# Token rows read in quarters and turned by a block transpose on VectorE; expert weights in 8 KB pieces

## The chip, the cores and the metric

The kernel runs on 1 core of one Trainium2 chip. Times are device microseconds (us) of one execution. The core has TensorE (matmuls, with the load of the stationary operand shown apart as PEld), VectorE (DVE), ScalarE (ACT), GpSimd (POOL) and SyncE (SP), which here only issues transfers; the transfers run on 16 DMA engines.

## The reference

One layer of a vision tower on 16 images of 96x96x3: patches are projected to 256 channels, a class token is put ahead, which gives 16 x 37 = 592 tokens; then causal attention with 16 heads; then a mixture of 8 experts, each token going to the one that scores highest. All float32. The part that the change touches is the last:

```python
gates = jax.nn.softmax(logits, axis=1)
idx = jnp.argmax(gates, axis=1)                 # one of E = 8 experts for each token
scores = jnp.take_along_axis(gates, idx[:, None], axis=1)
h = jax.nn.gelu(jnp.einsum('td,edf->etf', x, w1) + b1[:, None, :], approximate=False)   # w1: 8 x 256 x 1024
y = jnp.einsum('etf,efd->etd', h, w2) + b2[:, None, :]                                  # w2: 8 x 1024 x 256
out = jnp.take_along_axis(y, idx[None, :, None], axis=0)[0] * scores
```

## The kernel before

The kernel writes every engine's instructions out by hand, with semaphores between them. Patches, norms, attention and the routing take the first 69 us. The rest is the expert stage.

**Tiles of tokens.** Each expert gets a tile of up to CAP = 112 slots. After the routing GpSimd writes ("spreads") each token's row to its slot in an HBM scratch tensor `slot_scratch`, 1024 rows apart per expert. A row is 640 floats (2560 B): 256 of the residual, 256 of the normalised token, its id, its score, padding. Early on the first 112 rows of each expert are cleared from a tile `nil`. SyncE waits for all five spreads and then reads the rows of each expert t back (`load_rows`, L367), one transfer of 112 rows per expert, in the order 2, 3, 0, 1, 4, 5, 6, 7, one row per partition. For experts 0 and 1 (ONCHIP = 2) the turned tile is made on the chip (`dispatch`), so they need the row only for the residual, the score and the id.

**What an expert does.** `hidden(t)` multiplies w1 with the turned tile `xt` (channels on partitions, 2 x 128 channels, 112 slots as columns) into PSUM: 64 records of TensorE. ScalarE applies gelu. `down(t)` multiplies with w2: 32 records. VectorE's `result(t)` adds bias, score and residual, and GpSimd scatters the 112 rows to the output (`scatter`). For the last expert `down_halves` and `last_result` do that in two halves.

**Turning the rows.** For experts 2 to 7 TensorE turns the rows with four matmuls against the identity (`turn_rows`, 8 records, L819), and VectorE copies the result from PSUM to `xt` (`rows_turned`, L1126). On TensorE turn 2 stands in the middle of down(1), turn 3 after down(1), and turn t + 1 between hidden(t) and down(t - 1) for t from 3. The order there is: hidden(0), hidden(1), down(0), down(1), hidden(2), hidden(3), down(2), hidden(4), down(3) and so on to hidden(7), down(6), down_halves(7). On VectorE the order is rows_turned(2), rows_turned(3), result(0), result(1), and then rows_turned(t + 1), result(t - 1) for t from 3. hidden(t) waits for `xt_ready` of its tile, `down(t)` for `y_ready` of tile t - 2.

**Weights.** A ring of RING = 4 buffers holds the experts' weights. w1[t] and w2[t] are 1 MB each. SyncE loads experts 0 to 2 from about 42 us on, expert 3 from 60 us on. Experts 4 to 7 follow the row reads in the same queue, each after a wait for `y_ps`, the end of down(t - 4). In HBM, w1 is read as two pieces of 4 KB per partition, w2 as eight pieces of 1 KB.

**Value rows.** The values of the attention go through HBM too: they are read back (L354) for each half of the batch by three copies of 32 rows and three of 5 rows, each row as eight pieces of 1 KB, and meanwhile 256 KB of the second half are stored (L348).

With these inputs no expert overflows its 112 slots; the branches for that case are not taken.

Of the kernel before, what the change touches and what calls it, by code (L numbers as in the profile page):

```python
# [44 lines left out]
CAP = 112  # L45
HALVES = ((0, 64), (64, CAP))
# [13 lines left out]
ROW = 2 * D + 128  # L60
# [69 lines left out]
def vit_tower(nc, embed_in, places_in, b_proj, w_qkv, b_qk, b_v, w_out, w_out_t, b_out, b_out_c, wg, w_red_t, w1, b1, w2, b2,  # L130
              cf_d, cb_d, iota_d, out):
    ctx = ExitStack()
    with ctx:
# [75 lines left out]
        hz = sb("hz", [P, NT, ROW])  # L209
# [5 lines left out]
        hz_id = hz[:, :, :].bitcast(U32)[:, :, 2 * D]  # L215
        hz_score = hz[:, :, 2 * D + 1]
# [38 lines left out]
        xt = late(2 * KD * CAP).rearrange("p (b k n) -> p b k n", b=2, k=KD)  # L255
        yout = pos[:, 0:2, :]
        hsum = sb("hsum", [P, 2, D])

        def row_of(t):
            r = t % E  # L260
            return rows[0:CAP, r, :] if r < RING else more[0:CAP, r - RING, :]
# [5 lines left out]
        vrow = hz[:, :, 0:D]  # L267
        v3 = [w[0:GS, RING - 1, :, :].rearrange("p a b -> p (a b)").rearrange("p (b d) -> p b d", d=D)
# [16 lines left out]
        def o_bank(u):  # L285
# [13 lines left out]
            xt_ps xt_ready hidden_ps gelu_ready y_ps y_ready  # L299
# [8 lines left out]
        gathered = [sem(f"gathered{t}") for t in range(E)]  # L308

# [13 lines left out]
        def _(sp):  # L323
# [20 lines left out]
            sp.dma_start(of_expert[0:CAP, :, :], nil[0:CAP, :].unsqueeze(1).to_broadcast([CAP, E, ROW]))\  # L344
# [21 lines left out]
            def load_rows(t):  # L366
                sp.dma_start(row_of(t), of_expert[0:CAP, t, :]).then_inc(gathered[t], 16)  # L367

            sp.wait_ge(q["spread"], 16 * NT)
            for t in (*range(ONCHIP, RING), *range(ONCHIP), *range(RING, E)):  # L370
                load_rows(t)
            for t in range(RING, E):
                load_expert(t)
            sp.wait_ge(q["meta_ready"], 1)
            n = sp.value_load(meta[0:1, 2 * OVF:2 * OVF + 1], min_val=0, max_val=OVF)
            with sp.If(n > 0):
                for t in range(E):
                    sp.wait_ge(gathered[t], 16)
                for i in range(OVF):
                    sp.dma_start(of_expert[(i + 1) * CAP:(i + 2) * CAP, :, :], nil[0:CAP, :].unsqueeze(1).to_broadcast([CAP, E, ROW]))\  # L380
                      .then_inc(q["spill_cleared"], 16)
                sp.wait_ge(q["spread"], 16 * 2 * NT)
            for i in range(OVF):
                with sp.If(n > i):
                    e = sp.value_load(meta[0:1, i:i + 1], min_val=0, max_val=E - 1)
                    row = sp.value_load(meta[0:1, OVF + i:OVF + i + 1], min_val=0, max_val=(E + 1) * APART - CAP)
# [975 lines left out]
```

## Time and profile before

| | |
|---|---|
| time, median of 3 runs | 133.79 us (132.52 to 134.82) |
| the profiled execution | 133.56 us |
| its span, first to last instruction | 131.7 us |
| TensorE busy | 122.0 us |
| VectorE, ScalarE, GpSimd busy | 57.3, 47.8, 43.7 us |
| moved by DMA | 32.77 MB, mean 249 GB/s |

The span is what the profile shows; the time has 1.86 us around it. Busy time of TensorE is that of pipelined matmuls, so it tells when the engine had work, not that it was at its peak. The chain that ended last names, at each moment, the work that the end depended on. In the rows below "x8" is the number of records merged; an fp32 matmul leaves two records.

### The profile page before, as it was taken

What the parts mean: (1) busy time and instruction counts of PE and PEld (TensorE: products, weight loads), DVE (VectorE), ACT (ScalarE), POOL (GpSimd) and SP (SyncE); (2) the same over time, 40 slices, a digit from 0 to 9 for tenths busy, and PEclk for the clock granted to TensorE, in tenths of its full rate; (3) what the DMA queues carried; (4) which work ended last, traced back from release to release, by engine and by line L of the source; (5) the groups of instructions that cost most, each with busy time, mean ns of one, the idle gap of its engine ahead of it and who ended that gap; (6) DMA issues with size and microseconds to landing.
All of it is one profiled execution on the core that took longest, in us unless ns stands there. A gap on an engine that the chain in (4) does not pass through costs nothing.

```text
span 131.7 us, 3630 instructions
## 1 busy us (share of the span) xinstructions
PE 122.0 (93%) x1492; PEld 100.7 (76%) x1492; DVE 57.3 (43%) x181; ACT 47.8 (36%) x145; POOL 43.7 (33%) x59
## 2 busy tenths in 40 slices
PE   7959999999999999999998599999999999999970
PEld 2637888877667778797898399998798888888860
DVE  1230499670997858789867000160212121220320
ACT  0300002456575757564535182024515060606000
POOL 8800013590067049445857400022020201102052
PEclk9999999999999999999999999999999999999999
DMA  4999999149719999999999839999999998100011
GB/s 121 279 346 371 398 404 353 47 124 212 132 32 215 143 338 365 379 383 360 384 391 369 307 87 267 279 282 364 396 352 390 300 347 296 39 5 24 2 33 30
DMA packets 19698, 32.77 MB, mean 249 GB/s; under 512 B 1794, under 2 KB 13701, under 8 KB 19678
## 3 DMA queue, kind: packets, MB, share of 16 engines
q1 hardware_dynamic: 18126, 30.06, 71.6%
q0 software_dynamic: 784, 2.12, 4.4%
q10 hardware_dynamic: 768, 0.31, 0.9%
q8 instruction: 14, 0.23, 0.7%
q14 instruction: 6, 0.05, 0.1%
HBM read 27.41 MB, written 5.38 MB: 249 GB/s over the span
## 4 chain that ended last, share of the span: by engine, by line
PE 81%; DVE 5%; DMA 5%; issue 3%; POOL 1%; ACT 1%; SPq 1%; POOLq 0%; DVEq 0%
PE ps L838 20%; PE ps L854 18%; PE ps L548 9%; DMA early<-embed_in 5%; PE ps L695 5%; PE ps L609 4%; PE ps L708 4%; PE ps L739 4%; PE ps L602 3%; PE ps L677 3%; PE ps L702 2%; PE ps L819 2%; PE ps L808 2%; PE ps L635 2%; DVE wide L942 1%
## 5 line engine op out<-in xcount | busy, mean ns | idle before, releaser
L530 ACT ACTIVATE early<-ps,b1s 128x112 f32<-128x112 f32 x64 | 17.1, 358 | 33.6 <-PE ps L838 29.4
L838 PE MATMUL ps<-early,w1s 128*64 128x112 f32 x512 | 27.3, 260 | 2.1 <-issue 2.1
L838 PEld LDWEIGHTS ps<-early,w1s 128*64 128x64 f32 x512 | 25.6, 137 | 3.8 <-issue 3.4
L854 PE MATMUL ps<-w2s,early 128*64 128x256 f32 x224 | 25.6, 379 | 0.0
L854 PEld LDWEIGHTS ps<-w2s,early 128*64 128x64 f32 x224 | 18.2, 130 | 4.8
L548 PE MATMUL ps<-early 128*128 128x256 f32 x60 | 15.3, 408 | 1.7 <-DMA early<-embed_in 1.6
L548 PEld LDWEIGHTS ps<-early 128*128 128x128 f32 x60 | 11.5, 201 | 4.7 <-DMA early<-embed_in 3.2
L1126 DVE COPY early<-ps 128x224 f32<-128x224 f32 x6 | 2.4, 392 | 27.3 <-PE ps L819 27.3
L1271 POOL DMA_INDIRECT out<-pos,early x4 | 3.8, 943 | 27.6 <-DVE pos L1144 27.3
L609 PE MATMUL ps<-xnt,wqkv 128*128 128x296 f32 x32 | 9.1, 422 | 0.0
L1271 POOL DMA_INDIRECT out<-pos,wide x3 | 2.9, 979 | 17.5 <-DVE pos L1144 17.5
L955 DVE TENSOR_REDUCE negmax<-ps 101x16 f32<-101x592 f32 x8 | 6.2, 774 | 5.6 <-PE ps L635 5.5
L1196 POOL TENSOR_TENSOR rstd<-veps,cf 128x1 f32<-128x1 f32 x5 | 3.2, 632 | 16.0 <-DVE veps L903 16.0
L415 ACT ACTIVATE xnt<-ps 128x256 f32<-128x256 f32 x5 | 1.8, 382 | 17.5 <-PE ps L589 17.5
L695 PEld LDWEIGHTS ps<-vbd,probst 111*64 111x64 f32 (+1 forms) x192 | 6.1, 125 | 1.3 <-issue 0.9
L609 PEld LDWEIGHTS ps<-xnt,wqkv 128*128 128x128 f32 x32 | 5.8, 190 | 1.8 <-issue 0.2
L695 PE MATMUL ps<-vbd,probst 111*64 111x51 f32 (+2 forms) x192 | 6.7, 215 | 0.4
L452 ACT ACTIVATE probs<-probs 101x592 f32<-101x592 f32 x8 | 5.6, 698 | 3.0 <-DVE probs L959 2.9
L1224 POOL TENSOR_TENSOR vbd<-w1s,cf 111x512 f32<-111x512 f32 x4 | 4.1, 1056 | 7.6 <-DMA w1s<-v_scratch 7.6
L677 PE MATMUL ps<-cf,probs 101*111 101x101 f32 x48 | 6.2, 266 | 0.2 <-ACT probs L452 0.2
L484 ACT ACTIVATE probst<-ps 111x303 f32<-111x303 f32 x16 | 5.9, 427 | 1.3 <-PE ps L677 1.3
L959 DVE TENSOR_TENSOR probs<-ps,negmax 101x592 f32<-101x592 f32 x8 | 6.2, 774 | 0.3
(148 smaller groups left out, 178.1 us busy)
## 6 DMA issues: line engine op xcount, KB each, us to landing
w1s<-w SPq DMA_DIRECT2D x8, 1024.0 KB, 13.0
w2s<-w SPq DMA_DIRECT2D x8, 1024.0 KB, 13.8
early<-embed_in SPq DMA_DIRECT2D x5, 448.0 KB, 8.3
slot_scratch<-nil SPq DMA_DIRECT2D x1, 2240.0 KB, 14.9
early<-slot_scratch SPq DMA_DIRECT2D x4, 280.0 KB, 4.2
wide<-slot_scratch SPq DMA_DIRECT2D x4, 280.0 KB, 7.2
b2s<-b SPq DMA_DIRECT2D x4, 256.0 KB, 7.9
wqkv<-w_qkv SPq DMA_DIRECT2D x1, 768.0 KB, 11.7
```

The source lines that it names most:

```text
L452: nc.scalar.activation(probs[:, u % 2, 0:ALLS], probs[:, u % 2, 0:ALLS], ACT.Exp).then_inc(q["probs_ready"], 1)
L484: nc.scalar.activation(probst[:, u % 2, half * GH * ROWS:(half + 1) * GH * ROWS], ps[0:GS, BP + half, 0:GH * ROWS], ACT.Copy).then_inc(q[" ...
L530: nc.scalar.activation(gt[:, t % 2, f, :], ps[:, 2 * (t % 2) + f // 4, (f % 4) * CAP:(f % 4 + 1) * CAP], ACT.Gelu, bias=b1t[:, f:f + 1]).t ...
L548: return nc.tensor.matmul(ps[:, j, 0:D], emb[:, k, D + j * P:D + (j + 1) * P], emb[:, k, 0:D], start=(k == 0), stop=(k == KE - 1))
L609: m = nc.tensor.matmul(ps[:, QK_BANK[a][n], 0:HALF], wqkv[:, k, col:col + P], xnt[:, k, a * HALF:(a + 1) * HALF], start=(k == 0), stop=(k ...
L677: m = nc.tensor.transpose(ps[0:GS, BP + half, g * ROWS:(g + 1) * ROWS], probs[:, u % 2, at:at + GS], ident[0:ROWS, 0:ROWS])
L695: m = nc.tensor.matmul(ps[a * ROW_B:a * ROW_B + w, o_bank(u), g * GH * VW:g * GH * VW + n], probst[:, u % 2, at:at + w], vbd[:, col:col + ...
L838: m = nc.tensor.matmul(ps[a * ROW_B:(a + 1) * ROW_B, 2 * (t % 2) + f // 4, (f % 4) * CAP:(f % 4 + 1) * CAP], w1s[:, r, k, c:c + ROW_B], xt ...
L854: m = nc.tensor.matmul(ps[n0:n1, 4 + t % 2, 0:D], gt[:, t % 2, f, n0:n1], w2s[:, r, f, :], start=(f == 0), stop=(f == FT - 1))
L955: link(V.tensor_reduce(negmax[:, u % 2, :].rearrange("p (r h) -> p r h", r=2), s3, AX.X, ALU.max, negate=True))
L959: V.tensor_tensor(probs[:, u % 2, 0:ALLS].rearrange("p (r h s) -> p r h s", r=2, s=S), s3, negmax[:, u % 2, :].rearrange("p (r h) -> p r h ...
L1271: pool.indirect_dma_start(out, bass.IndirectOffsetOnAxis(row_of(t).bitcast(U32)[:, 2 * D:2 * D + 1], 0), yout[0:CAP, t % 2, :], None, boun ...
```

## The change

- A row in the scratch tensor is laid out anew: padding, score and id ahead (AHEAD = 128 floats), then residual, then the normalised token. Size and padding stay.
- The normalised part of a tile's rows is read on its own (`load_blocks`), for 128 slots: quarter b of the 256 channels goes to partitions 32b to 32b + 31, slot 4a + i to partition 32b + a, block i. The rest of the row that is needed (score, id, residual, 258 floats) is read by `load_rows`, for tiles from 2 on in the order (i, a), so that slot 4a + i comes to partition 28i + a.
- One VectorE transpose of 32x32 blocks per tile makes `xt` from the blocks. `turn_rows` and the PSUM copy go. `hidden` reads `xt` as four groups of 28 columns, 32 apart.
- The transpose puts channel 2p + k on partition p, so w1 is read as "(p k) f" for tiles from 2 on, 8 KB in one run per partition. w2 is laid out anew by the host, for all tiles, so that a partition's 8 KB are one run.
- 128 rows of each expert are cleared instead of 112.
- SyncE's order becomes: blocks 2, 3; rows 0, 1, 2, 3; weights 4; blocks 4, rows 4, blocks 5, rows 5; weights 5; blocks 6, rows 6, blocks 7, rows 7; weights 6; weights 7.

```diff
-ROW = 2 * D + 128
+AHEAD = 128
+ROW = AHEAD + 2 * D
...
+        def slots_of(t, k):
+            if t < ONCHIP:
+                return xt[:, t, k, 0:CAP]
+            return xt[:, t % 2, k, :].rearrange("p (i a) -> p i a", i=NQ)[:, :, 0:CA]
...
-                sp.dma_start(w1s[:, r, :, :], w1[t].rearrange("(k p) f -> p k f", p=P)).then_inc(loaded_w1[r], 16)
-                sp.dma_start(w2s[:, r, :, :], w2[t].rearrange("(k p) d -> p k d", p=P)).then_inc(loaded_w2[r], 16)
+                of_chunks = "(k p) f -> p k f" if t < ONCHIP else "(p k) f -> p k f"
+                sp.dma_start(w1s[:, r, :, :], w1[t].rearrange(of_chunks, p=P)).then_inc(loaded_w1[r], 16)
+                sp.dma_start(w2s[:, r, :, :], w2[t]).then_inc(loaded_w2[r], 16)
...
-            sp.dma_start(of_expert[0:CAP, :, :], nil[0:CAP, :].unsqueeze(1).to_broadcast([CAP, E, ROW]))\
+            sp.dma_start(of_expert[0:P, :, :], nil[:, :].unsqueeze(1).to_broadcast([P, E, ROW]))\
...
-            def load_rows(t):
-                sp.dma_start(row_of(t), of_expert[0:CAP, t, :]).then_inc(gathered[t], 16)
+            def load_blocks(t, slots):
+                sp.dma_start(blocks_of(t).rearrange("p (i n) -> p i n", i=NQ),
+                             slots[:, AHEAD + D:ROW].rearrange("s (b n) -> b s n", b=NQ)).then_inc(blocks_in[t % E], 16)
+
+            def load_rows(t, slots):
+                cols = slice(AHEAD - 2, AHEAD + D)
+                if t < ONCHIP:
+                    sp.dma_start(row_of(t)[:, cols], slots[0:CAP, cols]).then_inc(gathered[t], 16)
+                else:
+                    sp.dma_start(row_of(t)[:, cols], slots[0:CAP, cols].rearrange("(a i) n -> i a n", i=NQ))\
+                      .then_inc(gathered[t % E], 16)
 
             sp.wait_ge(q["spread"], 16 * NT)
-            for t in (*range(ONCHIP, RING), *range(ONCHIP), *range(RING, E)):
-                load_rows(t)
+            for t in range(ONCHIP, RING):
+                load_blocks(t, of_expert[0:P, t, :])
+            for t in range(RING):
+                load_rows(t, of_expert[0:P, t, :])
             for t in range(RING, E):
                 load_expert(t)
+                if t < RING + 2:
+                    for a in (2 * t - RING, 2 * t - RING + 1):
+                        load_blocks(a, of_expert[0:P, a, :])
+                        load_rows(a, of_expert[0:P, a, :])
...
-            def turn_rows(t):
-                pe.wait_ge(gathered[t % E], 16 * (t // E + 1))
...
-                                w1s[:, r, k, c:c + ROW_B], xt[:, t % 2, k, :], start=(k == 0), stop=(k == KD - 1))
+                                w1s[:, r, k, c:c + ROW_B], slots_of(t, k), start=(k == 0), stop=(k == KD - 1))
...
             def rows_turned(t):
-                dve.wait_ge(q["xt_ps"], t - ONCHIP + 1)
+                dve.wait_ge(blocks_in[t % E], 16 if t < E + ONCHIP else 32)
                 dve.wait_ge(q["hidden_ps"], 2 * (t - 1))
-                V.tensor_copy(xt[:, t % 2, :, :],
-                              ps[:, 6 + t % 2, 0:KD * CAP].rearrange("p (k n) -> p k n", k=KD))\
-                    .then_inc(q["xt_ready"], 1)
+                V.transpose(xt[:, t % 2, :, :].rearrange("p k (i a) -> p k i a", i=NQ),
+                            blocks_of(t).rearrange("p (i c k) -> p k i c", i=NQ, c=QB)).then_inc(q["xt_ready"], 1)
...
-        "w2": a["L0_ffn_w2"],
+        "w2": a["L0_ffn_w2"].reshape(E, FT, P, D).transpose(0, 2, 1, 3),
```

## Rows read from the trace of the kernel before

**Rows 1.** The page: TensorE, granted clock and DMA in 40 slices, chain.

```profile
PE 122.0 (93%) x1492; PEld 100.7 (76%) x1492; DVE 57.3 (43%) x181; ACT 47.8 (36%) x145; POOL 43.7 (33%) x59
...
PEclk9999999999999999999999999999999999999999
DMA  4999999149719999999999839999999998100011
...
PE 81%; DVE 5%; DMA 5%; issue 3%; POOL 1%; ACT 1%; SPq 1%; POOLq 0%; DVEq 0%
```

**Rows 2.** Chain that ended last, in order: start us, us, what, records merged.

```profile
33.45 0.77 DVE probs L959
...
71.75 0.42 issue
...
74.64 0.45 issue
...
90.53 0.24 issue
...
92.94 0.39 PE ps L819 x8
93.33 3.46 PE ps L854 x32
...
110.60 3.07 PE ps L838 x64
...
117.51 3.07 PE ps L838 x64
120.58 3.45 PE ps L854 x32
124.03 2.15 PE ps L808 x32
```

**Rows 3.** Timeline of SyncE's queue: start us, us of issuing, line, what.

```profile
10.00 2.01 SPq L344 DMA_DIRECT2D slot_scratch<-nil  x1
26.05 0.37 SPq L348 DMA_DIRECT2D v_scratch<-hz  x1
...
77.08 1.89 SPq L367 DMA_DIRECT2D early<-slot_scratch  x4
```

**Rows 4.** Timeline of VectorE: start us, us, what, idle before it and releaser.

```profile
68.76 0.27 DVE L1097 COPY early<-ps 128x112 f32<-128x112 f32 x1 [0.41 <-PE ps L739]
...
84.32 0.39 DVE L1126 COPY early<-ps 128x224 f32<-128x224 f32 x1 [12.08 <-PE ps L819]
...
107.18 0.39 DVE L1126 COPY early<-ps 128x224 f32<-128x224 f32 x1 [2.91 <-PE ps L819]
```

**Rows 5.** DMA in two windows of 1 us, from 66 and from 97 us.

```profile
DMA packets 130, 0.41 MB, mean 414 GB/s; under 512 B 9, under 2 KB 9, under 8 KB 130
...
DMA packets 325, 0.35 MB, mean 349 GB/s; under 512 B 2, under 2 KB 319, under 8 KB 325
```

**Rows 6.** Windows: busy us of each engine, clock, DMA share, GB/s; value rows.

```profile
31.00:34.00 3.00, 3.00 (x30) 2.12 (x29) 1.33 (x2) 0.73 (x2) 0.00 (x0) 1.00 1.15 185
...
35.00:36.00 1.00, 1.00 (x22) 0.79 (x14) 1.00 (x3) 1.00 (x3) 0.00 (x0) 1.00 0.33 64
36.00:37.00 1.00, 1.00 (x6) 0.72 (x5) 0.97 (x3) 1.00 (x3) 0.00 (x0) 1.00 0.14 34
```

**Rows 7.** Windows, columns as in rows 6; the token rows are read.

```profile
78.00:79.00 1.00, 1.00 (x19) 0.99 (x17) 0.00 (x0) 0.55 (x4) 0.00 (x0) 1.00 0.79 202
79.00:80.00 1.00, 1.00 (x13) 0.97 (x10) 0.00 (x0) 0.79 (x4) 0.00 (x0) 1.00 1.08 369
...
80.00:84.00 4.00, 4.00 (x45) 3.92 (x43) 0.00 (x0) 0.00 (x0) 0.00 (x0) 1.00 0.97 253
```

**Rows 8.** DMA issues: size of each, us from issue to landing.

```profile
slot_scratch<-nil SPq DMA_DIRECT2D x1, 2240.0 KB, 14.9
...
early<-slot_scratch SPq DMA_DIRECT2D x1, 280.0 KB, 3.0
```

More of the change, by code:

```diff
@@ L45 @@
 CAP = 112
+QB = 32
+NQ = P // QB
+CA = CAP // NQ
 HALVES = ((0, 64), (64, CAP))
@@ L254, in vit_tower, with buffer_of, blocks_of @@
         gt = late(2 * FT * CAP).rearrange("p (b f n) -> p b f n", b=2, f=FT)
-        xt = late(2 * KD * CAP).rearrange("p (b k n) -> p b k n", b=2, k=KD)
+        xt = late(2 * KD * P).rearrange("p (b k n) -> p b k n", b=2, k=KD)
         yout = pos[:, 0:2, :]
         hsum = sb("hsum", [P, 2, D])
+        def buffer_of(t):
+            r = t % E
+            return rows[:, r, :] if r < RING else more[:, r - RING, :]
         def row_of(t):
-            r = t % E
-            return rows[0:CAP, r, :] if r < RING else more[0:CAP, r - RING, :]
+            return buffer_of(t)[0:CAP, :]
+        def blocks_of(t):
+            return buffer_of(t)[:, AHEAD + D:ROW]
         w1s = sb("w1s", [P, RING, KD, F])
@@ L298, in vit_tower @@
             nil_ready slots_cleared ids_ready spread spill_cleared soon_ps soon0_ready soon1_ready count_ps count_ready hsum_ready
-            xt_ps xt_ready hidden_ps gelu_ready y_ps y_ready
+            xt_ready hidden_ps gelu_ready y_ps y_ready
             meta_ready half_ids half_ps half_ready half_out
@@ L308, in vit_tower @@
         gathered = [sem(f"gathered{t}") for t in range(E)]
+        blocks_in = [sem(f"blocks_in{t}") for t in range(E)]
         block = ctx.enter_context(nc.Block())
@@ L378, in _ @@
                     sp.wait_ge(gathered[t], 16)
+                for t in range(ONCHIP, E):
+                    sp.wait_ge(blocks_in[t], 16)
                 for i in range(OVF):
-                    sp.dma_start(of_expert[(i + 1) * CAP:(i + 2) * CAP, :, :], nil[0:CAP, :].unsqueeze(1).to_broadcast([CAP, E, ROW]))\
+                    sp.dma_start(of_expert[(i + 1) * P:(i + 2) * P, :, :], nil[:, :].unsqueeze(1).to_broadcast([P, E, ROW]))\
                       .then_inc(q["spill_cleared"], 16)
@@ L385, in _ @@
                     e = sp.value_load(meta[0:1, i:i + 1], min_val=0, max_val=E - 1)
[L386 removed]
+                    row = sp.value_load(meta[0:1, OVF + i:OVF + i + 1], min_val=0, max_val=(E + 1) * APART - P)
                     r = (E + i) % RING
@@ L397, in _ @@
                     sp.wait_ge(scattered[i % 2], 16 * (i // 2 + 1))
-                    sp.dma_start(row_of(E + i), slot_d[bass.ds(row, CAP), :]).then_inc(gathered[i], 16)
+                    load_blocks(E + i, slot_d[bass.ds(row, P), :])
+                    load_rows(E + i, slot_d[bass.ds(row, P), :])
             sp.wait_ge(scattered[0], 16 * E // 2)
@@ L810, in down_halves @@
                     m.then_inc(q["half_ps" if h == 0 else "y_ps"], 1)
-            def turn_rows(t):
-                pe.wait_ge(gathered[t % E], 16 * (t // E + 1))
-                if t >= ONCHIP + 2:
-                    pe.wait_ge(q["xt_ready"], t - ONCHIP - 1)
-                for k in range(KD):
-                    for a in range(2):
-                        c = D + k * P + a * ROW_B
-                        m = nc.tensor.matmul(ps[a * ROW_B:(a + 1) * ROW_B, 6 + t % 2, k * CAP:(k + 1) * CAP],
-                                             row_of(t)[:, c:c + ROW_B], ident[0:CAP, 0:CAP], start=True, stop=True)
-                m.then_inc(q["xt_ps"], 1)
             def hidden(t):
@@ L849, in down @@
                 for f in range(FT):
-                    if t == 1 and f == FT // 2:
-                        turn_rows(2)
                     pe.wait_ge(q["gelu_ready"], FT * t + f + 1)
@@ L861, in _ @@
             down(1)
-            turn_rows(3)
             hidden(2)
@@ L865, in _ @@
                 hidden(t)
-                if t + 1 < E:
-                    turn_rows(t + 1)
                 down(t - 1)
@@ L874, in _ @@
                     with pe.If(n > i):
-                        turn_rows(E + i)
                         hidden(E + i)
```

40 lines of the change are left out of this document (20 added, 20 removed).

## The prediction

> **What bounds the kernel now.** I read the page first: TensorE is busy 93% of a 131.7 us span and makes up 81% of the chain that ended last; the granted clock is at its full level (2.4 GHz) in all 40 slices [rows 1]. Then the chain in order of time, for the expert stage from about 78 us [rows 2]: pieces touch each other, TensorE runs with no idle time but one of 0.24 us, and every expert costs hidden 3.07, down 3.46 and one turn of its rows (`turn_rows`) 0.39 us. The profile of VectorE shows why nothing else matters there: it copies a turned tile in 0.39 us and sat idle 2.9 to 12 us before it [rows 4]. Then the DMA line of the page and SyncE's issues [rows 1, 3]: the 16 DMA engines are about fully busy from 79 to 111 us, but TensorE waits for no weight. So this stage is TensorE's, with the transfers close behind, and I have to cost both.
>
> **What is removed.** `turn_rows` runs six times (tiles 2 to 7), 48 records in all. 6 x 0.39 = 2.34 us [rows 2] leave a chain without gaps. With nothing else changed the span would be 131.7 - 2.34 = 129.4 us.
>
> **What replaces it on VectorE.** A block transpose of 128x256 instead of the copy of 128x224 (0.39 us, [rows 4]). The trace has no transpose; below, a copy of half the size took 0.27 us [rows 4], above, the softmax pass over 592 columns took 0.77 us [rows 2]. Take 0.4. It is hidden: between its copies VectorE idles 2.9 us or more, and xt of tile t+1 is made one tile early. Only when the rows land late does it lie on the path, once per tile. What queues behind its wait is `result` of an earlier tile, and behind that the scatter; they follow 0.5 us later and `down` wants them a whole tile later.
>
> **The weights in 8 KB pieces.** Costs from full windows: 1 KB pieces, 349 GB/s on 16 engines, 319 large packets in 1 us, so 16/319 = 50 ns each; mostly 4 KB pieces, 121 large packets of 3.4 KB, 132 ns each [rows 5]. A line through both gives 12 ns + 0.035 ns per byte (estimates from here on): 299 ns for 8 KB. An engine's share of a 1 MB tensor is 8 pieces, 2.4 us; w2 before took 64 x 50 = 3.2 us. That is 0.8 us less per w2 load, but no TensorE time hangs on it now: zero on the path. The strided second operand of hidden (4 groups of 28 columns) has as many columns as before: zero; above, the trace has no row for it, so rival 4 asks what it would eat. Clearing 128 instead of 112 rows moves 2560 instead of 2240 KB, 0.8 us more at about 400 GB/s; it landed at 10.0 + 14.9 = 24.9 us, and SyncE's next transfer starts only at 26.05 [rows 3, 8]: hidden, with 0.35 us left.
>
> **The row reads, the step on which all hangs.** Before: one read per tile, 112 rows of 2560 B, 7 pieces on each of 16 engines. After, per tile from 2 on: (a) a block read of 4 quarters x 128 slots, 512 pieces of 256 B, and (b) a row read ordered (i, a), 4 x 28 pieces of 1032 B. The outermost count on the source side is 4 in both. What does that do to the spread over engines? The trace has one case of a small outer count: the value rows are read by three copies of 32 rows (8 KB each in 1 KB pieces, 16 pieces per engine) and three of 5 rows (40 pieces each). After them 256 pieces are stored, 16 per engine. If the 5-row copies used all 16 engines, traffic would stop at once everywhere. Instead the share falls from 1.15 to 0.33 and 0.14 [rows 6]: 0.33 x 16 = 5.3 engines still work when the others are done, which is 5 engines with 3 x 8 = 24 pieces more each, about 75 ns x 24 = 1.8 us of tail. So a transfer spreads over as many engines as divide its outer count, and I expect (a) and (b) on 4 engines.
> The Trainium skill says the same as a rule ("DMA: Bandwidth & Descriptors", section on why a DMA increments its semaphore by 16): the largest count up to 16 that divides the slowest dimension of both sides, and the lowest-numbered engines take it. The trace agrees where it can, for a count of 5 (5.3 engines); for 4 it shows nothing. By that rule the sum is the one below; without it, that of the first rival.
>
> Price of a piece. 256 B: below, by the line, 21 ns. But reads of scratch are dearer than reads of weights: 1 KB pieces of the value rows went at 185 GB/s [rows 6], 88 ns each against 50, a factor of 1.8, and the rows of 2560 B at 253 GB/s [rows 7], 162 ns against 102, a factor of 1.6. 21 x 1.8 = 37; adding the difference of 38 instead gives 59; above, the whole 88. I take 35, since the nearest row is the scratch read scaled by size and fewer engines compete. A block read is then 128 x 35 = 4.5 us on its four engines (2.7 to 11.3). 1032 B: 48 by the line, 80 to 88 as the scratch read; I take 64, 28 x 64 = 1.8 us (1.35 to 2.5). Rows 0 and 1 keep 16 engines, 0.5 us each. An expert's weights are 2 x 2.4 = 4.8 us on every engine.
>
> **The sum on the four engines**, in the order in which SyncE issues. The first read of before was issued at 77.08; its 280 KB at 369 GB/s take 0.8 us and it landed after 3.0, at 80.1 [rows 3, 7, 8]; so traffic starts at about 78.2 and landing adds 1.1. Blocks 2, 3 end 87.2; rows 0, 1 88.1; rows 2, 3 91.7; weights 4 96.5; blocks 4 101.0; rows 4, blocks 5, rows 5 109.1; weights 5 113.9; blocks 6, rows 6, blocks 7, rows 7 126.5; w1 of expert 6 128.9, landed 130.0; the last w2 lands at 137.2. In one line: 78.2 + 6x4.5 + 1 + 6x1.8 + 5x2.4 + 1.1 = 130.0 to 130.1. The waits on y_ps before experts 4 to 7 are all met earlier than the four engines get there, so nothing lets them idle.
> TensorE: the two turns gone, hidden(2) starts at 85.6 (block 2 is turned by 84.2: in time), hidden(3) at 88.9, down(2) ends 95.4. hidden(4) waits for block 4 (102.1 + 0.4): stall 7.1. down(3) ends 109.0; hidden(5) waits for its w1 (112.6): 3.6. down(4) ends 119.1; hidden(6) waits for its w1 (130.0): 10.9. From there hidden, down, hidden, down, down_halves and the tail: 3.07 + 3.46 + 3.07 + 3.45 + 2.15 + 5.52 = 20.7 [rows 2]. Span 150.7; check: 131.7 - 2.3 + 21.6 = 151.0. The profiled execution took 133.56 for its span of 131.7, 1.86 around it, and stands 0.2 below the median of 133.79. 150.8 + 1.9 = **152.7 us**.
> Bounds, same sum: 21 ns and 1.35 us give hidden(6) at 116.2 and 138.8 us; 59 ns and 2.2 us give 149.6 and 172; 88 ns and 2.5 us give 175 and 198.
>
> **Rivals.** (1) The reads do spread over 16 engines (the two sides are re-cut so that 128 or 112 comes first). For it: nothing in this trace; against: the five busy engines of [rows 6]. Then a block read takes 1.1 us, the queue is lighter than before, TensorE has no gap: 129.4 + 1.9 = 131.2 us; 2% faster begins at 131.1. It decides as soon as block plus row read cost under 2.7 us on the busiest engine: hidden(6) could start at 110.60 - 5 x 0.39 = 108.65, and 78.2 + 1 + 12 + 1.1 are fixed. It may gain a little more: TensorE lost 1.83 us in five gaps of 0.29 to 0.45 from 71.8 to 75.1 (the first and the last stand in [rows 2]), while the spreads kept the DMA busy; w2 loads shorter by 0.8 us could end that sooner, at best 1 us: 130.2.
> (2) Four engines, but 256 B cost 10 ns (at 28 GB/s an engine needs 9 for the bytes): b + r = 2.6, no stall, again 131.2 us. Against: the 12 ns floor of the line. From 17 ns a piece it is over 2% slower.
> (3) Four engines and dear pieces, 60 to 88 ns, as the 1 KB reads of scratch: 173 to 198 us.
> (4) The change doesn't do what it says: hidden gets longer by its strided operand (0.05 us for each of 6 tiles eats little, 0.39 eats all), or bigger pieces delay the instructions in those five gaps. 133.6 us if all of the 2.34 is eaten.
>
> **Chances.** Forecast (21 to 60 ns on four engines) 0.63; (3) 0.12; (1) 0.17, of which 0.10 beyond 2%; (2) 0.05; (4) 0.03. A measurement of this kernel, 132.5 to 134.8 in three runs, can tell about 2% from no change. Slower by over 2%: 0.63 + 0.12 + 0.01 of (2) = 0.76. Within: 0.07 + 0.04 + 0.03 = 0.14. Faster: 0.10. The likeliest one's own range is 139 to 173; to leave out no more than 2 in 10 it goes down to 131 and up to 176.
>
> **What the profile after would show.** `turn_rows` gone and 48 records fewer: certain. Block reads landing 5 us or more after issue, DMA busy share near a quarter (0.25 to 0.4) with few GB/s in long stretches between 80 and 125 us, gaps of TensorE of 7, 4 and 11 us ahead of hidden(4), (5), (6), put down to VectorE's transpose or to w1s: the four engines. If instead DMA stays near 1.0 with 350 GB/s and TensorE has no gap after 78 us, the spread is 16 and I am wrong by the whole stall. If the gaps are there but half as long, only the 35 ns was off. If w1s is never what is waited for but the transposes are, the order in the queue matters more than its length.

## The result, and the profile after

| | before | after |
|---|---|---|
| time, median (10 runs each) | 133.94 us (132.10 to 135.28) | 139.79 us (138.10 to 141.09) |
| ratio | | 1.049, 95% interval 1.042 to 1.055 |
| profiled execution, its span | 133.56, 131.7 us | 140.01, 138.1 us |
| TensorE busy | 122.0 us | 122.5 us |
| moved by DMA | 32.77 MB | 32.49 MB |

The change costs 5.9 us between the medians. The ratio leaves out the executions more than 1.5% above the fastest of their kernel and the profiled ones, so it is not the 1.044 of the medians. The forecast was 152.7: slower is right, and so are the place and the mechanism, but the loss is a third of what was said.

The page of after: busy time, granted clock and DMA in 40 slices of 3.45 us, then the chain that ended last by engine and by line.

```profile
PE 122.5 (89%) x1444; PEld 99.9 (72%) x1444; DVE 57.6 (42%) x181; ACT 48.1 (35%) x145; POOL 43.8 (32%) x59
...
PEclk9999999999999999999999999999999995599998
DMA  4999997388399999999772359624962799700001
...
PE 55%; SPq 21%; DMA 11%; DVE 5%; issue 3%; POOL 1%; ACT 1%; POOLq 0%; DVEq 0%
SPq L393 16%; PE ps L862 12%; PE ps L876 8%; DMA early<-embed_in 6%; DMA w1s<-w 5%; PE ps L584 5%; PE ps L731 5%; PE ps L645 4%; PE ps L744 4%; PE ps L775 4%; PE ps L638 3%; PE ps L713 3%; PE ps L738 2%; SPq L385 2%; PE ps L843 2%
```

Against [rows 1]: 48 records of TensorE are gone, which are the six turns. TensorE's share of the chain fell from 81 to 55%, and SyncE, 1% before, has 21%, most of it at L393, the row read. The DMA row has holes of 2 to 5 near 76, 92 and 105 us, where before had a single slice of 3. And the clock has two slices at half from 114 to 121 us, which before had nowhere.

TensorE's timeline from hidden(3) on (start us, us, line, operation, records; in brackets the idle time before it and what ended it). L862 is hidden, L876 down, L843 down_halves.

```profile
83.62 6.37 PE L862 MATMUL ps<-early,w1s 128*64 128x112 f32 x127
...
94.03 3.29 PE L862 MATMUL ps<-early,w1s 128*64 128x112 f32 x64 [0.49 <-issue]
97.12 3.65 PE L876 MATMUL ps<-w2s,early 128*64 128x256 f32 x32
101.33 3.29 PE L862 MATMUL ps<-early,w1s 128*64 128x112 f32 x64 [0.56 <-DMA w1s<-w]
104.45 3.62 PE L876 MATMUL ps<-w2s,early 128*64 128x256 f32 x32
114.25 6.16 PE L862 MATMUL ps<-early,w1s 128*64 128x112 f32 x64 [6.18 <-DMA w1s<-w]
120.25 3.62 PE L876 MATMUL ps<-w2s,early 128*64 128x256 f32 x32
123.70 3.23 PE L862 MATMUL ps<-early,w1s 128*64 128x112 f32 x64
126.77 3.62 PE L876 MATMUL ps<-w2s,early 128*64 128x256 f32 x32
```

The three gaps are ahead of the three tiles that were named, hidden(4), (5) and (6), at 0.5, 0.6 and 6.2 us. The last one waits for w1 of expert 6, and the 64 records after it take 6.16 us in place of 3.3. From the start of hidden(2) to the end of the span it is 138.1 - 83.6 = 54.5 us, and it was 131.7 - 86.1 = 45.6. The 8.9 more are 7.2 of gaps and 2.9 of slow matmuls, less 1.6 for the four turns that stood in that stretch, and 0.4 of small differences. hidden(2) itself starts 2.5 earlier, 0.8 by the two other turns and 1.7 because this execution was ahead from its first transfers on (the clearing was issued at 8.00 us, against 10.00 in [rows 3]); that makes the 6.4 by which the span grew.

SyncE's queue (start us, us of issuing). L385 is the block read, L393 the row read on the new order, L391 that of rows 0 and 1, L357 and L358 the weights.

```profile
74.32 1.81 SPq L385 DMA_DIRECT2D early<-slot_scratch  x2
...
81.41 0.58 SPq L385 DMA_DIRECT2D wide<-slot_scratch  x1
82.03 9.21 SPq L393 DMA_DIRECT2D wide<-slot_scratch  x1
...
96.22 7.39 SPq L393 DMA_DIRECT2D wide<-slot_scratch  x1
...
107.20 0.47 SPq L357 DMA_DIRECT2D w1s<-w  x1
```

In [rows 3] the reads were handed over in about 0.47 us each. Here one row read holds SyncE for 9.21 us and another for 7.39. The row read itself is small. By its place what it waits for is room in the queues, since the weights of an expert and a block read are in front of it; this is read from the order and not tested.

Windows (busy us of PE, PEld, DVE, ACT, POOL with counts, then granted clock, DMA share, GB/s): a block read alone, the weights of expert 6, and hidden(6) with its weights still coming. Then the packets of the first window.

```profile
77.00:78.00 1.00, 1.00 (x13) 0.85 (x11) 0.00 (x0) 0.92 (x4) 0.00 (x0) 1.00 0.32 73
...
112.00:113.00 1.00, 0.00 (x0) 0.00 (x0) 0.00 (x0) 0.00 (x0) 0.00 (x0) 1.00 1.02 418
113.00:114.00 1.00, 0.00 (x0) 0.00 (x0) 0.00 (x0) 0.00 (x0) 0.00 (x0) 0.69 1.01 417
114.00:115.00 1.00, 0.75 (x8) 0.75 (x10) 0.00 (x0) 0.00 (x0) 0.00 (x0) 0.50 1.02 415
```

```profile
DMA packets 284, 0.07 MB, mean 73 GB/s; under 512 B 284, under 2 KB 284, under 8 KB 284
```

A block read occupies 0.32 of the DMA time and moves 73 GB/s where weights get 418. A share of 0.32 would be 5 engines, but the profile counts 18 ns for each of these pieces, and they overlap. The records behind this window say four. The start times of its 284 pieces fall into four interleaved sequences of 71, each with steps of 14 or 15 ns (the first: 77.000, 77.015, 77.029, 77.043 us). And the semaphore of each block read, and of each row read of tiles 2 to 7, rises once soon after the issue and then four times as the data lands, while that of the rows of tile 0 or 1 rises sixteen times. 284 pieces of 256 B in 1 us on four engines are 71 each, **14.1 ns a piece**. The prediction had 35.

VectorE's transposes, by place of the source (partitions x elements, count, busy us, mean ns, idle before).

```profile
L1144 DVE STREAM_TRANSPOSE early<-wide 128x256 f32<-128x256 f32 x4 | 1.8, 446 | 17.0 <-DMA wide<-slot_scratch 17.0
L1144 DVE STREAM_TRANSPOSE early<-early 128x256 f32<-128x256 f32 x2 | 0.9, 446 | 9.7 <-DMA early<-slot_scratch 9.7
```

0.45 us each, 0.4 forecast, and always waiting for the block read before it.

### The profile page after: what moved, and what is told of

Its sections match the earlier page's. It is cut to its first block, busy times and chain, and to the rows that moved or that the text cites. A ratio compares the mean times of both kernels' runs of the same rounds, so it can differ in the third digit from the quotient of the medians.

```text
span 138.1 us, 3535 instructions
## 1 busy us (share of the span) xinstructions
PE 122.5 (89%) x1444; PEld 99.9 (72%) x1444; DVE 57.6 (42%) x181; ACT 48.1 (35%) x145; POOL 43.8 (32%) x59
## 2 busy tenths in 40 slices
DMA packets 14913, 32.49 MB, mean 235 GB/s; under 512 B 4813, under 2 KB 9430, under 8 KB 13102
## 4 chain that ended last, share of the span: by engine, by line
PE 55%; SPq 21%; DMA 11%; DVE 5%; issue 3%; POOL 1%; ACT 1%; POOLq 0%; DVEq 0%
SPq L393 16%; PE ps L862 12%; PE ps L876 8%; DMA early<-embed_in 6%; DMA w1s<-w 5%; PE ps L584 5%; PE ps L731 5%; PE ps L645 4%; PE ps L744 4%; PE ps L775 4%; PE ps L638 3%; PE ps L713 3%; PE ps L738 2%; SPq L385 2%; PE ps L843 2%
## 5 line engine op out<-in xcount | busy, mean ns | idle before, releaser
L862 PE MATMUL ps<-early,w1s 128*64 128x112 f32 x512 | 30.2, 277 | 9.1 <-DMA w1s<-w 6.7
L862 PEld LDWEIGHTS ps<-early,w1s 128*64 128x64 f32 x512 | 28.2, 148 | 11.8 <-DMA w1s<-w 7.7
L566 ACT ACTIVATE early<-ps,b1s 128x112 f32<-128x112 f32 x64 | 17.3, 357 | 41.5 <-PE ps L862 37.3
L876 PE MATMUL ps<-w2s,early 128*64 128x256 f32 x224 | 25.5, 379 | 0.0
L876 PEld LDWEIGHTS ps<-w2s,early 128*64 128x64 f32 x224 | 17.9, 131 | 5.4
L584 PE MATMUL ps<-early 128*128 128x256 f32 x60 | 14.6, 394 | 0.5 <-DMA early<-embed_in 0.4
L1161 DVE SCALAR_TENSOR_TENSOR pos<-ps,wide,hsum 112x256 f32<-112x256 f32 x3 | 1.5, 484 | 20.4 <-issue 20.4
L1144 DVE STREAM_TRANSPOSE early<-wide 128x256 f32<-128x256 f32 x4 | 1.8, 446 | 17.0 <-DMA wide<-slot_scratch 17.0
L1214 POOL TENSOR_TENSOR rstd<-veps,cf 128x1 f32<-128x1 f32 x5 | 3.2, 633 | 14.1 <-DVE veps L921 14.1
L451 ACT ACTIVATE xnt<-ps 128x256 f32<-128x256 f32 x5 | 1.7, 382 | 16.4 <-PE ps L625 16.4
```

What stands on the lines that cost most here:

```text
L566: nc.scalar.activation(gt[:, t % 2, f, :], ps[:, 2 * (t % 2) + f // 4, (f % 4) * CAP:(f % 4 + 1) * CAP], ACT.Gelu, bias=b1t[:, f:f + 1]).t ...
L584: return nc.tensor.matmul(ps[:, j, 0:D], emb[:, k, D + j * P:D + (j + 1) * P], emb[:, k, 0:D], start=(k == 0), stop=(k == KE - 1))
L862: m = nc.tensor.matmul(ps[a * ROW_B:(a + 1) * ROW_B, 2 * (t % 2) + f // 4, (f % 4) * CAP:(f % 4 + 1) * CAP], w1s[:, r, k, c:c + ROW_B], sl ...
L876: m = nc.tensor.matmul(ps[n0:n1, 4 + t % 2, 0:D], gt[:, t % 2, f, n0:n1], w2s[:, r, f, :], start=(f == 0), stop=(f == FT - 1))
```

## The experiments

Three theories stood at the start. **A**: the block and row reads run on four engines, and since all transfers pass through one queue the weights wait behind them. **B**: what costs is the small size of the pieces, wherever they run. **C**: it is the order, weights of expert 4 ahead of the reads of tiles 4 and 5. (The expectation of the first run uses C for something else, SyncE's handing over of the additional copies.) Apart from these, the slow hidden(6) asked for a test of its own. In each diff "-" is the changed kernel unless something else is said.

### Both reads cut into quarters by hand

```diff
-                sp.dma_start(blocks_of(t).rearrange("p (i n) -> p i n", i=NQ),
-                             slots[:, AHEAD + D:ROW].rearrange("s (b n) -> b s n", b=NQ))
+                n = D // NQ
+                for b in range(NQ):
+                    sp.dma_start(blocks_of(t)[b * QB:(b + 1) * QB, :].rearrange("p (i n) -> p i n", i=NQ),
+                                 slots[:, AHEAD + D + b * n:AHEAD + D + (b + 1) * n])
...
-                    sp.dma_start(row_of(t)[:, cols], slots[0:CAP, cols].rearrange("(a i) n -> i a n", i=NQ))
+                    by_i = slots[0:CAP, cols].rearrange("(a i) n -> i a n", i=NQ)
+                    for i in range(NQ):
+                        sp.dma_start(row_of(t)[i * CA:(i + 1) * CA, cols], by_i[i])
```

> Only the cut of the reads changes: each block read is issued as 4 copies (one per quarter, 32 partitions), each row read of tiles 2 to 7 as 4 copies of 28 rows. Same bytes, same 256 B and 1032 B pieces, same order. Theory A (the stalls come from reads confined to 4 of 16 DMA engines): no TensorE gap ahead of hidden(4) to hidden(7), block read landing within 3 us, span 131.7 - 2.3 = 129.4, so about 131 us, 2% under the kernel before. Theory B (the small 256 B pieces themselves are the cost, however they are spread): the gaps stay, 139 us. Theory C (SyncE's hand-over is the cost): 16 issues per pair of tiles more, at 0.45 us each, so the weights of expert 5 are issued later than 91 us and the time stays above 134.

Measured: 138.12 us (135.47 to 139.37), ratio to the kernel before on the same chip 1.039 (1.028 to 1.050). SyncE's first block reads, its issue of the w1 of expert 5 and, below them, the packets from 79 to 80 us:

```profile
74.79 5.82 SPq L387 DMA_DIRECT2D early<-slot_scratch  x8
...
96.80 0.37 SPq L357 DMA_DIRECT2D w1s<-w  x1
```

```profile
DMA packets 250, 0.06 MB, mean 56 GB/s; under 512 B 250, under 2 KB 250, under 8 KB 250
```

Theory A in its simple form missed: with the reads spread, at most about 1% came back, and the intervals (1.028 to 1.050 here, 1.042 to 1.055 for the changed kernel) leave open whether anything did. What came is the third outcome of the expectation, the hand-over: the weights of expert 5 are issued at 96.80 us, later than 91, and the time is above 134. Eight copies of 128 pieces take SyncE 5.82 us, 0.73 each, and at best 250 pieces a microsecond go out in that time, less than the 284 of the four engines. With eight copies per tile in place of two SyncE was issuing nearly all the time.

### Only the block read in quarters

The first half of that diff alone.

> Only the block reads are issued as 4 copies, the row reads keep their outer count of 4. Theory A: the row reads cost 28 pieces of about 36 ns = 1.0 us on 4 engines per tile, the block reads 2.0 before; two thirds of the load on the four engines goes, the sum for w1 of expert 6 falls by about 12 us, below the point of 108.65 from which TensorE has no stall: about 131 us again. Theory B: 139 us.

Measured: 134.78 us (134.40 to 135.31), ratio 1.012 (1.003 to 1.021).

```profile
96.28 3.29 PE L864 MATMUL ps<-early,w1s 128*64 128x112 f32 x64 [1.57 <-issue]
...
111.56 3.29 PE L864 MATMUL ps<-early,w1s 128*64 128x112 f32 x64 [2.02 <-DMA w1s<-w]
```

Three quarters of the loss are gone; the time lies between the 131 and the 139 that the theories gave. The gaps are 3.6 us in place of 7.2, the last is 2.0 in place of 6.2, and hidden(6) after it takes 3.29, so that the 2.9 us of slow matmuls are gone too. So A has a large part: the same 256 B pieces at no higher rate, but off the four engines, let the weights through. It also shows what cutting the row read did in the run before: 138.12 against 134.78 on the same chip. That run's profile is of its fastest execution (135.47, granted clock 0.999) and shows 1 us of the difference. The three that the ratio rests on took 137.9 to 139.4 us with mean granted clocks of 0.958 to 0.979, which is 6 to 12 us at half clock in each (an estimate: twice the missing share, times the span). So a good part of the rest is clock, lost as in the slow hidden(6) above, and the one execution without that loss stands at 1.016 (135.47 against 133.38); no profile shows after which gap it was lost.

### The reads of all tiles ahead of the weights

```diff
+            for a in range(RING, E):
+                load_blocks(a, of_expert[0:P, a, :])
+                load_rows(a, of_expert[0:P, a, :])
             for t in range(RING, E):
                 load_expert(t)
-                if t < RING + 2:
-                    for a in (2 * t - RING, 2 * t - RING + 1):
-                        load_blocks(a, of_expert[0:P, a, :])
-                        load_rows(a, of_expert[0:P, a, :])
```

> The kernel after with one change: all block and row reads of tiles 2 to 7 are issued ahead of the weights of experts 4 to 7, as the rows were in the kernel before. If the order does not matter and only the sum of work on the four engines does (theory A as predicted), w1 of expert 6 lands at the same 114 us and the time is 139 to 140 us. If alternating costs by itself (theory C: SyncE blocks for 9.2 and 7.4 us on a row read while twelve engines run dry), hidden(4) waits until about 99 us for its weights and nothing waits after it: span 133 to 136, so 134 to 138 us.

Measured: 141.57 us (140.05 to 142.95), ratio 1.065 (1.053 to 1.077).

```profile
102.18 5.29 PE L861 MATMUL ps<-early,w1s 128*64 128x112 f32 x64 [8.23 <-DMA w1s<-w]
107.31 3.62 PE L875 MATMUL ps<-w2s,early 128*64 128x256 f32 x32
110.76 3.23 PE L861 MATMUL ps<-early,w1s 128*64 128x112 f32 x64
```

SyncE in that kernel, with nothing but reads queued:

```profile
80.46 0.54 SPq L385 DMA_DIRECT2D wide<-slot_scratch  x1
...
84.60 0.54 SPq L385 DMA_DIRECT2D wide<-slot_scratch  x1
...
88.59 0.54 SPq L385 DMA_DIRECT2D wide<-slot_scratch  x1
...
92.25 0.54 SPq L385 DMA_DIRECT2D wide<-slot_scratch  x1
...
95.71 0.47 SPq L357 DMA_DIRECT2D w1s<-w  x1
```

C fell, though the time is above what either theory had (139 to 140 and 134 to 138): the order moves the wait from hidden(6) to hidden(4), 8.2 us in place of 7.2 in all. It isn't quite without effect: w1 of expert 6 landed at 112.1 us, by its semaphore, where A had it unchanged at 114. Nothing waited for it there. The row of starts gives a price as well. Four tiles take 80.46 to 95.71, 3.8 us for one block read and one row read. The prediction had 6.3.

### Matmuls that do nothing in the gap

24 matmuls of constants ahead of hidden(6), whose result nobody reads.

```diff
+                if t == 6:
+                    for _ in range(24):
+                        nc.tensor.matmul(ps[:, BZ, :], one.to_broadcast([P, P]), one.to_broadcast([P, 2 * D]), start=True, stop=True)
```

> The kernel after plus 24 matmuls without a use (bf16, 512 columns, into a free PSUM bank) ahead of TensorE's wait for w1 of expert 6; they fill about 5 of the 6.3 us of that gap. If the half clock (1.2 GHz) under which hidden(6) took 6.16 instead of 3.1 us follows from TensorE having been idle before, the clock stays full and the end comes 3.0 us sooner, about 136.8 us. If it has another cause, 139.8 us.

Measured: 138.48 us (137.12 to 139.07), ratio 1.037 (1.024 to 1.049).

```profile
109.53 5.20 PE L851 MATMUL ps<-const-bfloat16-1.0 128*128 128x512 bf16 x23 [0.16 <-issue]
115.75 3.29 PE L865 MATMUL ps<-early,w1s 128*64 128x112 f32 x64 [1.03 <-DMA w1s<-w]
```

The granted clock is 1.00 over the whole span, and hidden(6) takes 3.29 us again. So the 6.16 us were the clock's: in the changed kernel it went to 0.69 in the last microsecond of a gap of 6.18 us and stood at 0.50, which is 1.2 GHz, until past 119 us. In this profile the reads were also issued 1.3 us later (75.60 against 74.32), so its span, 136.8, is only 1.3 lower. The ratio of 1.037 against 1.049 is 1.6 us; its interval holds a gain of 2.9 and, at its edge, none, so it is the profile that shows the gain.

### w2 alone, twice

The kernel before, with w2 in pieces of 8 KB and nothing else.

```diff
-                sp.dma_start(w2s[:, r, :, :], w2[t].rearrange("(k p) d -> p k d", p=P))
+                sp.dma_start(w2s[:, r, :, :], w2[t])
...
-        "w2": a["L0_ffn_w2"],
+        "w2": a["L0_ffn_w2"].reshape(E, FT, P, D).transpose(0, 2, 1, 3),
```

> The kernel before with one part of the change alone: w2 laid out so that a partition reads 8 KB in one run. As predicted: w2 loads finish sooner, TensorE does not wait for weights, so the time stays within 1% of before (133.4 us), at best 1 us less if the last loads leave the spreads and the start of the expert stage sooner. Rival: the long pieces hold up other traffic and cost 1 us or more.

Measured: 133.76 us (132.82 to 134.74), ratio 1.012 (1.005 to 1.018), though its span of 131.0 is shorter than the 131.7 of before. So the same kernel was measured once more.

> The kernel before with the new layout of w2 alone, the same kernel as in the earlier run of that change, once more. A real cost of about 1.1% comes again: ratio 1.011, 135.1 where the kernel before takes 133.6, and the profiled execution's own time lies 1 us or more over that of before. A difference of that session gives a ratio within 0.5% of 1.

Measured: 133.37 us (132.29 to 135.20, 12 runs), ratio 1.005 (1.001 to 1.008), span 131.1. By itself the layout saves nothing and may cost half a per cent. Neither profile shows where: the expert stage of TensorE is as before. The clocks on record show a part of it. Five of these twelve executions have a mean granted clock of 0.986 or 0.987, against one of the seventeen of the kernel before beside them, and the other seven have a median of 132.75 us against 132.60 for its other sixteen. A mean of 0.987 is one stretch of 3.4 us at half clock, such as the profile of the next run has from 73.65 to 77.06 us. Why it would come more often with this layout stays open, and so does whether it does: these are few executions. In all it is 0.5 or 1.2 of the 4.9 per cent that are lost.

### The block read twice

A second copy of each block read, into token rows that are no longer needed, and the transpose waits for both.

```diff
+                sp.dma_start(token_rows[:, t % 5, (t % E) // 5 * D:((t % E) // 5 + 1) * D].rearrange("p (i n) -> p i n", i=NQ),
+                             slots[:, AHEAD + D:ROW].rearrange("s (b n) -> b s n", b=NQ)).then_inc(blocks_in[t % E], 16)
```

> The kernel after with every block read issued twice, the second copy into spent token rows (which only the overflow branch, not taken here, would read again). If the time is set by a queue of work served in order by four engines, with 14.1 to 15 ns per 256 B piece as measured alone, each repeat adds 128 x 14.1 = 1.8 to 1.95 us to the chain up to w1 of expert 6: 6 x 1.9 = 11.5 us, span 149.6, about 151 us. With the 35 ns of the prediction it would be 27 us more. If the reads were hidden and something else set the time, less than 3 us more.

Measured: 152.61 us (150.52 to 153.99), ratio 1.144 (1.132 to 1.155).

```profile
102.32 5.92 PE L864 MATMUL ps<-early,w1s 128*64 128x112 f32 x64 [6.70 <-issue]
...
127.79 5.16 PE L864 MATMUL ps<-early,w1s 128*64 128x112 f32 x64 [9.45 <-DMA w1s<-w]
```

Six more block reads cost 12.8 us between the medians, 2.1 each, where 151 us was expected and 27 us more with the 35 ns of the prediction. From the profiles: hidden(6) starts 127.79 - 114.25 = 13.5 later, of which 2.1 are a later start of the reads (76.39 against 74.32); 11.5 / 6 = 1.9 us, or 15 ns for each of 128 pieces an engine. This is the queue that the prediction summed, in series, with a price of 1.9 in place of 4.5.

### All reads over 16 engines, each in few copies

The slots are dealt out differently: slot 32i + a goes to block i, so the transposed tile comes out in the natural order. Then the rows can be read by one copy of 112 rows, and hidden reads 112 columns in one run.

```diff
+                n = D // NQ
+                for b in range(NQ):
+                    sp.dma_start(blocks_of(t)[b * QB:(b + 1) * QB, :].rearrange("p (i n) -> p i n", i=NQ),
+                                 slots[:, AHEAD + D + b * n:AHEAD + D + (b + 1) * n].rearrange("(i a) n -> a i n", i=NQ))
...
-                    sp.dma_start(row_of(t)[:, cols], slots[0:CAP, cols].rearrange("(a i) n -> i a n", i=NQ))
+                    sp.dma_start(row_of(t)[:, cols], slots[0:CAP, cols])
...
-            return xt[:, t % 2, k, :].rearrange("p (i a) -> p i a", i=NQ)[:, :, 0:CA]
+            return xt[:, t % 2, k, 0:CAP]
```

> The block reads as 4 copies, one per quarter, each with its 32 partitions outermost and slot 32i + a in block i, so that the slots keep their order; then the row read is one copy of 112 rows (7 pieces on each of 16 engines instead of 28 on 4) and hidden reads 112 columns in one run. Against e2_blocks_split (134.8 us) only the row reads change. If the 1.4 us per tile that the row reads hold four engines are what is left, the gaps of 1.6 us ahead of hidden(4) and 2.0 ahead of hidden(6) go: 131 us. If what is left is SyncE's handing over (0.65 to 0.75 us for each copy of 128 pieces, 2.6 to 3 us per tile in which little else is moved), it stays at 134 to 135 us.

Measured: 131.24 us (129.50 to 132.00, 9 runs), ratio 0.984 (0.979 to 0.989).

```profile
95.02 3.29 PE L862 MATMUL ps<-early,w1s 128*64 128x112 f32 x64 [0.38 <-issue]
...
108.08 3.27 PE L862 MATMUL ps<-early,w1s 128*64 128x112 f32 x64
```

```profile
75.63 4.39 SPq L385 DMA_DIRECT2D early<-slot_scratch  x8
...
82.88 3.11 SPq L385 DMA_DIRECT2D wide<-slot_scratch  x4
86.04 0.68 SPq L394 DMA_DIRECT2D wide<-slot_scratch  x1
```

With the reads of tile 4 and 5 waiting in the queue behind weights, the packets from 89 to 90 us:

```profile
DMA packets 557, 0.31 MB, mean 313 GB/s; under 512 B 491, under 2 KB 531, under 8 KB 542
```

B fell here. The pieces are the same 512 of 256 B a tile, and the kernel is faster than before by about what the six turns cost; one gap of 0.38 us is left after 78 us. A in its full form holds: what hurts is that four engines have the whole of the two reads, since a weight tensor is complete only when its slowest engine is. (The operand of hidden changed too, but takes 3.07 us from the start of hidden to that of down in both forms.) The row read, up to 9.21 us of SyncE in the changed kernel, is handed over in 0.68. And once copies have piled up, the spread does buy speed: 416 of the 491 small packets above are pieces of 256 B, against 284 a microsecond on four engines.

### The same, with the weights between blocks and rows

```diff
             for t in range(RING, E):
+                load_blocks(t, of_expert[0:P, t, :])
                 load_expert(t)
-                if t < RING + 2:
-                    for a in (2 * t - RING, 2 * t - RING + 1):
-                        load_blocks(a, of_expert[0:P, a, :])
-                        load_rows(a, of_expert[0:P, a, :])
+                load_rows(t, of_expert[0:P, t, :])
```

> e7_natural with the issues for tiles 4 to 7 reordered: blocks(t), weights(t), rows(t) for each t, instead of the weights of one expert and then blocks and rows of two tiles. Blocks 4 then no longer stand behind 2 MB of weights: the gap ahead of hidden(4) goes (1.6 us). w1 of expert 6 has two block reads less ahead of it than in e7 only by one tile's (2.6 to 3 us), so the gap of 2.0 us ahead of hidden(6) goes too: 131 us, 2% below before. If the sum of the handing over is what counts, w1 of expert 7 is then the late one: 133 to 134 us.

Measured: 130.39 us (129.56 to 131.21), ratio 0.985 (0.978 to 0.992). TensorE has no gap at all from 74.25 us on and the span is 128.0. The step from 131.24 is too small for the intervals to tell.

### And with w2 as it was

The last kernel, with w2 read in pieces of 1 KB again.

> The natural-order kernel with the block read in four copies over 16 engines, order blocks, weights, rows of one expert, but with w2 laid out and read as in the kernel before (eight pieces of 1 KB per partition instead of one of 8 KB). The change of w2 on its own had cost 1.1% (0.5 to 1.8). If the 8 KB pieces of w2 cost something by themselves, this one is 1 to 1.5 us faster than the natural-order kernel, so 129.0 on the chip where that took 130.4 (ratio 0.975). If that 1.1% was a difference of builds or chips and not of the pieces, the ratio is 0.985 again; if the larger pieces help now that the block reads crowd the queue, it is 1 us or more slower (0.993 and up), since w2 costs 0.8 us more per expert on each DMA engine while TensorE has no gap to spare: a gap ahead of hidden(4) or hidden(6) would show.

Measured: 129.95 us (129.85 to 131.50, 5 runs), ratio 0.983 (0.977 to 0.989), not to be told from 0.985. One trace of the dearer w2 is there, ahead of hidden(7):

```profile
114.28 3.29 PE L860 MATMUL ps<-early,w1s 128*64 128x112 f32 x64 [0.74 <-DMA w1s<-w]
```

The 0.74 us is the size of the forecast saving of 0.8 per w2, and it is the whole difference of the spans (128.7 against 128.0). In this kernel the layout of w2 makes no difference that these runs can tell.

The steps in one place, as ratios to the kernel before on the same chip:

| block read | row read (tiles 2 to 7) | ratio | 95% |
|---|---|---|---|
| 1 copy, four engines | 1 copy, four engines | 1.049 | 1.042 to 1.055 |
| 1 copy, four engines, twice | 1 copy, four engines | 1.144 | 1.132 to 1.155 |
| 4 copies | 4 copies of 28 rows | 1.039 | 1.028 to 1.050 |
| 4 copies | 1 copy, four engines | 1.012 | 1.003 to 1.021 |
| 4 copies, natural slots | 1 copy of 112 rows | 0.984 | 0.979 to 0.989 |

## Why the prediction was right in kind and wrong in size

**The turns: right.** 48 records fewer, and once nothing else is in the way the kernel gains 2.1 us of the 2.34.

**The transpose, the strided operand, the larger clearing: right.** 0.45 us for 0.4, behind idle time. From the start of hidden(7) to that of down(6) it is 126.77 - 123.70 = 3.07 us with the strided operand, as in [rows 2] with the other. So rival 4 has nothing. The clearing landed at 24.0 us and SyncE's next transfer was issued at 24.3: hidden, with the 0.3 left that was forecast.

**Four engines: right**, and shown, by the four sequences of pieces and the four landings of each read, and by the step from 1.049 to 0.984 when the spread is changed and the pieces stay. The rule of the Trainium skill that the prediction weighed ("DMA: Bandwidth & Descriptors", section on why a DMA increments its semaphore by 16) says four for an outer count of 4; the trace agrees, with 73 GB/s against 418 for the weights.

**The price of a 256 B piece: the step that failed.** The prediction said "I take 35", with 21 as the lower end and summed it six times. It is 14.1 ns in the window of the block read and 15 from the doubled read, below even that end. Two steps made it so.

The larger, 14 of the 21 ns, is the factor of 1.6 to 1.8 for reads of scratch. It came from windows [rows 6, 7] in which all 16 engines were busy (shares of 1.15 and 0.97), and the block reads of the same scratch, with four engines at work, show none of it. Already in the kernel before, scratch was not the reason: the packet records behind [rows 6] have a median of 46 ns a piece for the value rows from 29.5 to 31 us, and of 94 ns for the same kind from 31 to 34. What lengthened them there isn't shown.

The smaller, 7 ns, is the line through two full windows [rows 5], which gave 12 ns for no bytes at all. For 1032 B it holds (48 by the line; measured on four engines, 45 to 53), but 256 B is a quarter of its smallest point, and there it was half too high. Rival 2 was turned down by that 12 ns, called a floor.

The prediction's own reading of such a case, "If the gaps are there but half as long, only the 35 ns was off", is roughly what happened, with gaps a third as long. The measured time lies just inside the likeliest case's own range, 139 to 173, at its low edge, and that is luck: it is there only by the loss of clock, which the prediction didn't have.

The Trainium skill has an account of this price in the same page, section "Why small descriptors are slow (HBM only)": 256 B are 8 beats of 32 B and each packet adds about 3 cycles, and 32 B of metadata go with each. At the 850 MHz of the page's section "Specifications", 11 cycles are 12.9 ns and 12, with a beat for the metadata, 14.1 (an estimate from that page); the trace agrees, at 14.1. By it a block read is 1.8 us, and it should have stood in the prediction as a rival.

**The row read: right.** 1.8 us forecast. Pieces of 1032 B run at 38 to 44 per half microsecond on the four engines, 45 to 53 ns, but with the thin stretches between two reads a tile's pair takes 3.8 us, which leaves 1.9 for the row read. That it came out near is partly chance: the prediction had 64 ns a piece and no thin stretches.

**The sum: right in form.** With the measured prices: traffic from 76.3 (forecast 78.2; the spreads landed 2.8 us earlier in this execution, at 74.3 against 77.1 in [rows 3], and the first block read ran at half rate for a microsecond), then 6 x 1.95 + 0.9 + 6 x 1.85 + 5 x 2.5 + 1.1 = 37.3 gives 113.6 for w1 of expert 6. It landed at 114.2. Of the 16.4 us between 130.0 and 113.6, the block reads are 15.3, the start 1.9, and rows and weights -0.8. So one term carries the miss. The row reads' 1.85 is the rest of the measured pair, so the sum checks the form and not each price. Of the 2.8 us, 1.7 are the head start named above. For the rest, the last spread landed 2.8 us after GpSimd issued it, in place of 3.9; in seven of the eight other profiles with the new rows it took 2.8 to 3.2 (4.5 in that of the doubled read), and 4.6 and 4.9 in the two with the old rows and the new w2. The cause of that stays open. Of the prediction's bounds, two don't come out of its own sum: 59 ns and 2.2 us give 150.8 and 173.4, for 149.6 and 172, and 21 ns and 1.35 us give 116.5, for 116.2; nothing rests on the difference.

**The stalls: right places, wrong sizes.** 0.5, 0.6 and 6.2 us for 7.1, 3.6 and 10.9. They are differences between two times of 100 us, so a block read of 2 in place of 4.5 takes the first two away and leaves the third: five tiles' worth of reads and four experts' weights are summed by then.

**The clock: missed.** The 20.7 us from hidden(6) to the end were rows at the full clock. They became 138.1 - 114.25 = 23.9, since hidden(6) took 6.16 us after its gap. With the forecast gaps of 7 and 11 us this would have been there twice, as the doubled read shows (5.92 and 5.16). It went against the miss in the price and hid a part of it: without it the changed kernel would be at about 139.8 - 2.9 = 136.9, 2% slower and below the range of 139 to 173.

**The rivals.** Rival 1 (16 engines, 131.2) is not what the change does, but the kernel with natural slots is that rival, at 131.24 and on the mechanism named, TensorE with one gap of 0.38 us. That the time agrees to 0.1 us is chance: on that chip the kernel before took 132.63, and 0.984 of the 133.79 from which the forecast started is 131.7. Rival 2 (cheap pieces on four engines) was half right: 14 ns is near its 10 and below the 17 from which it expected over 2%. Yet the kernel is 5% slower, since it reckoned a block and a row read at 2.6 us together, which measure 3.8, and no loss of clock. Its floor of 12 ns, named against it, held, if only by chance. Rival 3 is excluded.

## What to carry to other kernels

Ask of each transfer how many DMA engines it runs on before asking how many bytes it has: an outermost count of 4 put 128 KB and 113 KB a tile on four engines, and the weights behind them came late though the other twelve were idle. Rearrange so that the outer count on both sides is the 32, 112 or 128 of the partitions, even at the price of another dealing-out of the slots, but with few copies, since each one holds the issuing engine for about half a microsecond. And take the price of a small piece from a window in which that kind of piece runs alone: here a line through pieces of 1 KB and more was right at 1 KB and half too high at 256 B, and a factor taken while all engines were busy was not there when four worked alone.

## What the runs showed of the hardware that was not expected

- **Pieces of 256 B**: 14.1 ns each on four engines (284 per us). In copies of 128 over all engines they went at up to 250 to 271 per us while the queue was empty, since SyncE took 0.5 to 0.8 us to hand over a copy, and at 416 where copies had piled up behind weights. So more engines made a read faster only where it had been issued ahead; everywhere they kept it out of the weights' way.
- **Issuing blocks.** A row read of 113 KB held SyncE for 9.21 and 7.39 us in the changed kernel while weights were queued, and for 0.68 with the reads spread. Read from the order of the queue: an issue lasts until the fullest engine's queue has room. No run measured that alone.
- **The clock after a gap.** After 6.18 us without work TensorE ran at 1.2 GHz and 64 records took 6.16 us in place of 3.29. After gaps of 6.70, 8.23 and 9.45 us they took 5.92, 5.29 and 5.16; after 1.57, 2.02 and 3.21 us, 3.29. So a long wait for data cost 1.9 to 2.9 us more than itself, and matmuls that do nothing, put into the gap, took that back.
